# Image tokens: a plain load of query-point features in place of gathers, and two batches per block; feed-forward finish: loads one step ahead

## What was changed

The host lays out the four corner features of every query point as an array, and the kernel loads 128 x 8 KB of it per batch with one plain load, which takes the place of the eight query gathers. A block holds two batches; indices, weights and queries have two buffers each, written in turn, so that the copies at the end go. The second batch's features are loaded after the first batch's eighth tile. In the finish stage `ot`, `sx` and `x` have two buffers; attention outputs and `sx` are loaded in the block before the one that uses them, the first in a block of its own, and each block waits for its loads at its end.

```diff
-        idx = k.sb("idx", [128, TILES * POINTS], U32)
-        wgt = k.sb("wgt", [128, TILES, POINTS * 4])
-        q = k.sb("q", [128, TILES, C])
+        idx = k.sb("idx", [128, 2, TILES * POINTS], U32)
+        wgt = k.sb("wgt", [128, 2, TILES, POINTS * 4])
+        q = k.sb("q", [128, 2, TILES, C])
...
             @staticmethod
             def load(sp, b):
-                sp.dma_start(qidx[:], w["a_qidx"][bass.ds(b * 128, 128), :]).then_inc(s_i, 16)
+                sp.dma_start(gq[:].rearrange("p t k c -> p (t k c)"), w["a_qfeat"][bass.ds(b * 128, 128), :]).then_inc(s_i, 16)
                 sp.dma_start(first[:], w["a_first"][bass.ds(b * 128, 128), :]).then_inc(s_i, 16)
 
             @staticmethod
-            def gather(pool):
-                pool.wait_ge(s_i, 32)
-                for t in range(TILES):
-                    pool.indirect_dma_start(gq[:, t].rearrange("p k c -> p (k c)"), None, fmap,
-                                            bass.IndirectOffsetOnAxis(ap=qidx[:, t:t + 1], axis=0)).then_inc(s_gq, 16)
-
-            @staticmethod
-            def turn_features(pe):
-                pe.wait_ge(s_q, 1)
...
-                dve.wait_ge(s_gq, 16 * TILES)
+            def mix_features(dve, chain, r, to):
+                dve.wait_ge(s_i, 32 * (r + 1))
...
-        def batch(b, before, more):
-
-
+        def two_batches(b, before, more):
+
+
+            late = 1 if before else 0
+            inputs = 2 if more else 1
+            ALL = 2 * TILES
             with nc.Block() as block:
                 @block.sync
                 def _(sp):
-                    if more:
-                        Points.load(sp, b + 1)
+                    Points.load(sp, b + 1)
                     if before:
                         store(sp, b - 1, 1, s_late)
                     sp.wait_ge(s_v, HALF)
                     store(sp, b, 0, s_out)
-                    sp.wait_ge(s_out, 16)
-                    if before:
-                        sp.wait_ge(s_late, 16)
+                    sp.wait_ge(s_v, TILES)
+                    if more:
+                        sp.wait_ge(s_q, 1)
+                        sp.wait_ge(s_pt, 1)
+                        Points.load(sp, b + 2)
+                    store(sp, b, 1, s_late)
+                    sp.wait_ge(s_v, TILES + HALF)
+                    store(sp, b + 1, 0, s_out)
+                    sp.wait_ge(s_out, 32)
+                    sp.wait_ge(s_late, 16 * (late + 1))
 
                 @block.gpsimd
                 def _(pool):
-                    if more:
-                        Points.gather(pool)
-                    for t in range(GB, TILES):
-                        pool.wait_ge(s_m, t - GB + 1)
-                        gather(pool, t, idx)
-                    if more:
-                        pool.wait_ge(s_pt, 1)
-                        for t in range(GB):
-                            pool.wait_ge(s_m, t + TILES - GB + 1)
-                            gather(pool, t, next_idx)
-                        pool.wait_ge(s_gq, 16 * TILES)
+                    for r in range(2):
+                        for t in range(GB, TILES):
+                            pool.wait_ge(s_m, TILES * r + t - GB + 1)
+                            gather(pool, t, r)
+                        if r < inputs:
+                            pool.wait_ge(s_pt, r + 1)
+                            for t in range(GB):
+                                pool.wait_ge(s_m, TILES * (r + 1) + t - GB + 1)
+                                gather(pool, t, 1 - r)
                     for n in range(GB):
-                        pool.wait_ge(s_g[n], 16 * POINTS * (2 if more else 1))
+                        pool.wait_ge(s_g[n], 16 * POINTS * (2 + inputs))
...
 
-                    for t in range(TILES + 1):
-                        if t < TILES:
+                    for t in range(ALL + 1):
+                        r, at = t // TILES, t % TILES
+                        to = 1 - r
+                        if t < ALL:
                             weight(t)
-                        if more:
-                            if t == 2:
-                                Points.keep_features(dve, chain)
-                            elif t == 3:
-                                Points.gelu(dve, chain)
-                            elif t == 4:
-                                Points.corners(dve, chain)
-                            elif t == TILES:
-                                dve.wait_ge(s_pt, 1)
-                                take_over(dve, ((idx, next_idx), (wgt, next_wgt)))
+                        if r < inputs:
+                            if at == 2:
+                                Points.keep_features(dve, chain, r, to)
+                            elif at == 3:
+                                Points.gelu(dve, chain, r, to)
+                            elif at == 4:
+                                Points.corners(dve, chain, r, to)
                         if t >= 1:
                             score(t - 1)
-                            if more and t == TILES:
-                                take_over(dve, ((q, next_q),))
                             mix(t - 1)
-                        if more and t == 1:
-                            Points.mix_features(dve, chain)
-                        if more and t == 2:
-                            Points.hidden(dve, chain)
-                        if more and t == 3:
-                            Points.keep_hidden(dve, chain)
+                        if r < inputs:
+                            if at == 1:
+                                Points.mix_features(dve, chain, r, to)
+                            if at == 2:
+                                Points.hidden(dve, chain, r, to)
+                            if at == 3:
+                                Points.keep_hidden(dve, chain, r, to)
...
-        batch(0, False, True)
-        with nc.Fori(1, BATCH - 1) as b:
-            batch(b, True, True)
-        batch(BATCH - 1, True, False)
+        two_batches(0, False, True)
+        with nc.Fori(1, BATCH // 2 - 1) as i:
+            two_batches(2 * i, True, True)
+        two_batches(BATCH - 2, True, False)
...
-        x = k.sb("x", [128, NT, C])
-        sx = k.sb("sx", [128, NT, C])
-        ot = k.sb("ot", [NE * VS, NH, SEQ])
+        x = k.sb("x", [128, 2, NT, C])
+        sx = k.sb("sx", [128, 2, NT, C])
+        ot = k.sb("ot", [NE * VS, 2, NH, SEQ])
...
+        def load_attention(sp, b, slot):
+            for n in range(NH):
+                row = b * (G * VS) + n * (NE * VS)
+                sp.dma_start(ot[:, slot, n], att[bass.ds(row, NE * VS), :]).then_inc(s_ot, 16)
+            sp.dma_start(sx[:, slot, 0:8], sxn[bass.ds(b * SEQ, NIMG), :].rearrange("(t p) c -> p t c", p=128)).then_inc(s_ot, 16)
+            sp.dma_start(sx[0:TAIL, slot, 8], sxn[bass.ds(b * SEQ + NIMG, TAIL), :]).then_inc(s_ot, 16)
+
+        def load_rows(sp, b, slot):
+            sp.dma_start(x[:, slot, 0:8], h_in[bass.ds(b * SEQ, NIMG), :].rearrange("(t p) c -> p t c", p=128)).then_inc(s_x, 16)
+            sp.dma_start(x[0:TAIL, slot, 8], h_in[bass.ds(b * SEQ + NIMG, TAIL), :]).then_inc(s_x, 16)
+
+        with nc.Block() as block:
+            @block.sync
+            def _(sp):
+                load_attention(sp, 0, 0)
+                sp.wait_ge(s_ot, 96)
+        k.rewind()
+
+        def parts(b1, to, b2, of, b3=None, b_next=None):
 
 
             one, two = b1 is not None, b2 is not None
@@ -2031,17 +2040,16 @@
                 def _(sp):
                     if b3 is not None:
                         store(sp, b3, to)
+                    if b_next is not None:
+                        load_attention(sp, b_next, 1 - to)
                     if one:
-                        for n in range(NH):
-                            row = b1 * (G * VS) + n * (NE * VS)
-                            sp.dma_start(ot[:, n], att[bass.ds(row, NE * VS), :]).then_inc(s_ot, 16)
-                        sp.dma_start(sx[:, 0:8], sxn[bass.ds(b1 * SEQ, NIMG), :].rearrange("(t p) c -> p t c", p=128)).then_inc(s_ot, 16)
-                        sp.dma_start(sx[0:TAIL, 8], sxn[bass.ds(b1 * SEQ + NIMG, TAIL), :]).then_inc(s_ot, 16)
-                    if two:
-                        sp.dma_start(x[:, 0:8], h_in[bass.ds(b2 * SEQ, NIMG), :].rearrange("(t p) c -> p t c", p=128)).then_inc(s_x, 16)
-                        sp.dma_start(x[0:TAIL, 8], h_in[bass.ds(b2 * SEQ + NIMG, TAIL), :]).then_inc(s_x, 16)
+                        load_rows(sp, b1, to)
                     if b3 is not None:
                         sp.wait_ge(s_out, 32)
+                    if b_next is not None:
+                        sp.wait_ge(s_ot, 96)
+                    if one:
+                        sp.wait_ge(s_x, 32)
...
-        parts(0, 0, None, None)
-        parts(1, 1, 0, 0)
-        with nc.Fori(0, BATCH // 2 - 1) as i:
-            parts(2 * i + 2, 0, 2 * i + 1, 1, 2 * i)
```

(164 more changed lines are left out.)

10 lines of the change are left out of this document (removed).

## The computation

```python
# 16 images of 64 channels, 128 x 128; 1024 query points each, a fixed 32 x 32 grid
q_feat = bilinear_sample(feature_map, ref[:, :, None, :])[:, :, 0]     # fixed points: 4 corners each
queries = q_feat @ W_q.T
h = gelu(layer_norm(q_feat @ W_o1 + b_o1, ln_g, ln_b))
off = (h @ W_o2 + b_o2).reshape(B, Nq, NHEAD, 2) * OFFSET_SCALE
sampling_points = ref[:, :, None, :] + off * scale                     # 8 points a query, from the data
sampled = bilinear_sample(feature_map, sampling_points)
keys, values = sampled @ W_k.T, sampled @ W_v.T
attn = softmax(scores(queries, keys) / sqrt(dh))                       # 8 heads, over the 8 points
out = attn @ values
```

```python
gs = softmax(out @ gate_w + gate_b)                    # out: attention outputs, zeroed where sx == 0
mixed = sum over experts of out * gs
hn = layernorm(mixed + resid)
hx = relu(where(fx == 0, 0, fx @ fc1)); hx = where(fx == 0, 0, hx @ fc2)
hx = layernorm(hx + fx)
h = h + hx * softmax(hx @ fgate_w)
```

## Baseline

| what | before |
|---|---|
| measured, median of 3 | 13914.13 us (13909.86 to 13919.82) |
| the profiled execution's own time | 13911.96 us |
| its span | 13910.2 us |
| PE busy | 9279.1 us (67%) |
| DVE busy | 9125.2 us (66%) |
| ACT busy | 6907.8 us (50%) |
| POOL busy | 3876.4 us (28%) |
| mean granted TensorE clock | 0.755 of full speed |
| window 797.84 to 914.04 us (one batch of the image stage) | POOL busy 82.35 us (72 instructions), DVE 68.00 us, PE 57.97 us; DMA 84 GB/s |
| window 8880 to 9000 us (two blocks of the finish stage) | DVE busy 64.69 us, PE 44.83 us; DMA 32 GB/s |

### Its profile

One profiled execution on the slowest core, in us unless ns is written; L12 is line 12 of the kernel. 1 busy time (PEld: TensorE's weight loads), 2 busy tenths in 40 slices (PEclk: granted clock), 3 DMA queues, 4 the chain that ended last, 5 costly groups with the idle time before them and its releaser, 6 DMA issues. The chain is left out here.

```text
span 13910.2 us, 166639 instructions
## 1 busy us (share of the span) xinstructions
PE 9279.1 (67%) x55802; PEld 5819.1 (42%) x55802; DVE 9125.2 (66%) x16044; ACT 6907.8 (50%) x12024; POOL 3876.4 (28%) x7768
## 2 busy tenths in 40 slices
PE   4555544354454444569999889544499999998787
PEld 3444433233333333334444444344355555554333
DVE  4555544999999999446666666355566666665566
ACT  0000012888898888215555555211166666665444
POOL 6777730232232233330000000000022222222333
PEclk8777765555555555559999999655599999998899
DMA  2222210000000000232222222011000000000343
GB/s 76 84 84 84 84 42 5 3 3 4 3 3 4 3 3 3 67 76 38 38 38 38 35 39 35 25 28 28 22 5 6 6 5 5 6 5 10 72 83 72
DMA packets 496442, 439.98 MB, mean 32 GB/s; under 512 B 340081, under 2 KB 402199, under 8 KB 495335
## 3 DMA queue, kind: packets, MB, share of 16 engines
q1 hardware_dynamic: 440263, 279.91, 10.0%
q0 software_dynamic: 55456, 151.23, 3.7%
HBM read 347.13 MB, written 83.80 MB: 31 GB/s over the span
## 5 line engine op out<-in xcount | busy, mean ns | idle before, releaser
L1199 ACT ACTIVATE cs_junk_a<-cs_s,cs_cand 128x1056 bf16<-128x1056 f32 (+1 forms) x2080 | 2408.9, 1158 | 353.4 <-PEq L54 214.1
L2723 PE MATMUL es_ps_s<-es_qt,es_kz 128*128 128x352 f32 (+1 forms) x6912 | 2213.4, 475 | 94.9 <-issue 50.5
L1146 DVE TENSOR_SCALAR_CACHE_REDUCE cs_junk_d<-cs_s,cs_cand 128x1056 bf16<-128x1056 f32 x1664 | 2082.9, 1307 | 42.5 <-issue 25.0
L2637 DVE TENSOR_SCALAR_CACHE_REDUCE es_sc<-es_ps_s 128x1056 f32<-128x1056 f32 (+1 forms) x1152 | 1444.8, 1256 | 988.3 <-PE es_ps_s L2723 985.7
L1905 ACT ACTIVATE ds_pt<-ds_ps 128x512 f32<-128x512 f32 (+2 forms) x2624 | 1419.6, 567 | 1090.7 <-PE ds_ps L1824 708.7
L1694 DVE TENSOR_REDUCE ds_mx<-ds_ps 128x2 f32<-128x1024 f32 (+3 forms) x1536 | 1422.2, 954 | 665.1 <-PE ds_ps L1663 489.8
L2613 ACT ACTIVATE es_ex<-es_sc,es_nmax 128x1056 bf16<-128x1056 f32 (+1 forms) x1152 | 1352.7, 1174 | 967.2 <-DVE es_sc L2637 962.5
L2723 PEld LDWEIGHTS es_ps_s<-es_qt,es_kz 128*128 128x128 f32 (+1 forms) x6912 | 1281.5, 188 | 876.6 <-issue 175.1
L1820 PE MATMUL ds_ps<-ds_q,ds_ky 99*128 99x512 bf16 (+4 forms) x5376 | 1024.9, 269 | 159.0 <-issue 109.0
L465 PE MATMUL as_ps_t<-as_eye,as_m 128*128 128x128 f32 x4096 | 567.5, 305 | 708.5 <-DVE as_m L513 708.5
L1660 PE MATMUL ds_ps<-ds_ky,ds_q 96*128 96x512 bf16 (+3 forms) x3072 | 847.0, 338 | 91.1 <-DVE ds_mx L1694 39.9
(11 more groups left out here) (508 smaller groups left out, 17744.1 us busy)
## 6 DMA issues: line engine op xcount, KB each, us to landing
fs_gb_all<-gates_t SPq DMA_DIRECT2D x96, 704.0 KB, 10.4
ds_q<-qk SPq DMA_DIRECT2D x384, 132.0 KB, 3.8
attended<-ds_ot SPq DMA_DIRECT2D x256, 70.1 KB
hs_ot<-attended SPq DMA_DIRECT2D x64, 280.5 KB
ds_ky<-qk SPq DMA_DIRECT2D x384, 33.0 KB, 3.9
qk<-gs_hi SPq DMA_DIRECT2D x64, 165.0 KB, 2.1
qk<-gs_mid SPq DMA_DIRECT2D x64, 165.0 KB, 2.0
qk<-gs_lo SPq DMA_DIRECT2D x64, 165.0 KB, 2.0
```

Of the source, the lines that this page charges most:

```text
L1146: dve.tensor_scalar(junk_d[:, t], s[:, of, t], cand[:, of, t:t + 1], None, ALU.is_ge, ALU.add, accum_out=cnt[:, of, t:t + 1]).then_inc(s_c ...
L1199: act.activation(junk_a[0:n, t - ACT_TILES[0][0]], s[0:n, of, t], ACT.Sign, bias=cand[0:n, of, t:t + 1], scale=-1.0, accum_out=cnt[0:n, of ...
L2637: dve.tensor_scalar(sc[0:n, u % NB], ps_s[0:n, u % 2, :, 0:PART], -0.125, None, ALU.mult, ALU.min, accum_out=nmax[0:n, t, h:h + 1]).then_i ...
L2723: last = pe.matmul(ps_s[0:n, u % 2, j, 0:PART], kz[:, p % 2, hh, t // 3, 128 * (t % 3):128 * (t % 3) + n], qt[:, p % 2, j, :], start=True, ...
```

## Expected

GpSimd's gathers were taken to pace the image stage, and VectorE's load waits to be the finish stage's loss: 13914 - 232 - 164 = 13518 us, predicted as 13520 us, range 13450 to 13600 us.

## Measured

The kernel now needs 2.9% less time.

| what | before | after |
|---|---|---|
| median | 13911.99 us (13896.37 to 13919.82, 4 runs) | 13499.58 us (13494.64 to 13504.38, 4 runs) |
| ratio | | 0.9705, 95% interval 0.9688 to 0.9722 |
| span of the profiled execution | 13910.2 us | 13496.0 us |
| mean granted TensorE clock | 0.755 | 0.763 |

What follows compares the result with a forecast made beforehand.

Steps and rivals of the forecast that it cites:

- GpSimd sets the pace: Image-token stage: GpSimd's indirect gathers, 1.26 us apart, set the pace; one batch takes 116.2 us between first query gathers.
- The query gathers, 22.1 us a pair: Image stage: sixteen query gathers go per pair; 11.5 us gained in the second batch, only 10.6 in the first.
- The seam, 12.2 us a pair: Image stage: one seam between blocks, in which GpSimd stands still 12.2 us, goes per pair of batches.
- Held gathers, about 3 us a pair: Image stage: two more VectorE weightings fall among gathers, which then take up to 2.9 us, not 0.95; about 3 us lost.
- The load comes 2 us late: Image stage: 1 MB plain load takes about 15 us, wanted some 16 us into the block; may delay points 2 us.
- the image sum: Image stage: 29 us gained per pair after deductions, times eight pairs, 232 us.
- The finish stage, 164 us: Finish stage: 168 us of VectorE's 210.6 us load waits go, one more block costs about 4 us; net 164 us.
- The new block that loads the first rows: Finish stage: one block more costs about 4 us.
- The side that was argued against: Image stage: late 1 MB load costs over 26 us in each of 15 later batches, about 13930 us; slower, chance 0.02.

## Looking back

### Why the prediction was right

The change had two parts: in the image-token stage one plain load of the query points' features in place of eight gathers a batch, and two batches per block; in the feed-forward finish stage loads issued a block ahead into a second buffer. Measured were 13499.58 us after 13911.99, a ratio of 0.9705 (0.9688 to 0.9722); forecast were 13520.

**Main cause.** In the image stage GpSimd issues gathers without a pause, 1.26 us apart where nothing holds them, and stands still only at the seam of two blocks, so every gather and seam that goes comes off the time: 247 us. In the finish stage VectorE stood still at the head of every block until the block's own rows had landed: 168 us. With the finish stage put back the kernel took 13667.88 us, 168 us more than the changed one; with the plain load alone, 13753.99 us, 164 us less than before (13917.92 beside it); with the two-batch block alone, 83.5 us came off the stage. 163.9 and 83.5 us make 247.4 us of the measured 247.0.

**GpSimd sets the pace: right.** With eight gathers a batch added that nothing reads, while the features still came by the plain load, the kernel took 13623.56 us, 124 us more. So it is GpSimd's time, not earlier features, that was gained. What they cost was less than 15 times 11.5 us, as the step between gathers is 1.26 us, 10.1 us for eight, and some of it falls into the seam.

**The query gathers, 22.1 us a pair: nearly right.** Before the change the sixteen of a pair took 18.2 us busy and, as one more gap takes the place of the seam that goes, fifteen gaps of 0.3 us, 22.8 us. The step said that GpSimd would run into VectorE's sampling points in the first batch of a pair, 49.5 us after its first gather, and win only 10.6 us there. In one pair of the changed kernel it reached them 49.3 us after it, and they were ready 0.4 us earlier. The time was right, the cause only half so: the 32 gathers on the way, five of them held, take GpSimd those 49.3 us by themselves. After the start of the stage it waited for the points 3 times, 6.7 us in all.

**The seam, 12.2 us a pair: right.** Two waits of 12.2 us became one of 11.7, which is 12.8 us. The seam is ended by something else now: before, GpSimd waited for the list of indices and offsets to land; after, for the block's first weighting.

**Held gathers, about 3 us a pair: too small.** The 128 gathers of samples took 150.95 us in place of 146.15, so 4.8 us; 17 of them were held in place of 14. Two query gathers a pair were held as well before (2.41 and 2.43 us), and they are gone, so over all gathers of a pair 16 held ones became 17. A gather begun beside a weighting of 2.28 us took 2.88 us and ended 0.83 us after the weighting, where its neighbours took 0.95. The Trainium skill's page "SBUF — State Buffer", section "Who interferes with whom", has it that GpSimd shares its SBUF ports with VectorE, and that a VectorE instruction with two SBUF inputs, as this weighting is, contends with GpSimd where GpSimd reads SBUF. The trace agrees in that the gather is held; VectorE was not, with 2.27 to 2.33 us for every weighting. The same section says that a `tensor_tensor` did not stall a DMA of GpSimd; the indirect gathers of this case are stalled by one, and here the measurement decides.

**The load comes 2 us late: wrong.** This term stood on a load of 15 us, scaled from 10.4 us for 704 KB, and on VectorE wanting it 16 us into the block. The size was three times too large: where the trace shows the landing, the 1 MB load took 4.6 to 5.4 us, median 5.0, in 15 of 16 loads with gathers running beside, and in the changed kernel the first load was issued at 7.4 us and used at 12.4. The 16 us hold only for a block's first load, which VectorE used 15.1 to 19.6 us after its issue. The second load of a block, which the step left out, is used 6.7 to 8.1 us after its issue; a load of 15 us would have held VectorE there by 7 to 8 us. So the step erred twice, and the short load made up for what was left out: VectorE waited 3.4 us in all for the features, in 4 of the 15 later batches, each time for the second load of a block. The 2 us a pair were the largest term of the error of the image sum, 232 us forecast and 247 measured; the other terms nearly cancel: 22.8 + 12.8 - 4.8 = 30.8 us a pair, where 29 were summed and 30.7 measured.

**The finish stage, 164 us: right but for a term.** The 168 us of waits went whole; a block takes 59.4 to 59.9 us in place of 68.4 to 73.3. The new block that loads the first rows was put at 4 us, for which no row was given. It cost 0.6 us, since it takes the place of the same wait: from the stage's first load to the first use of the rows it is 8565.6 - 8537.3 = 28.3 us, and was 8814.82 - 8787.1 = 27.7. VectorE's waits for TensorE's transposes fell by 4.9 us as well, 175.0 to 170.1. The stage won 171.4 us.

**How near the sum came.** The image stage gave 15 us more than forecast and the finish stage 7 more, stages that no edit touches took 4 back, and the kernel before was 2 us faster in the median of four runs: 20 us under the forecast.

**The side that was argued against.** A load that lands over 26 us late in each batch would have eaten everything (26 us in 15 batches are 390 us, which makes 13908 and not the 13930 that was written). The longest wait for it in the steady part was 1.4 us.

### What to carry to other kernels

Find the engine whose timeline in a stage has no gaps but the seams, and price a change by what it takes from that engine and from the seams; an instruction there costs its whole step in the queue (here 1.26 us for a gather of 0.95). Indices that are known beforehand need no gather: the same megabyte by a plain load took no time of the pacing engine. For each load that takes a gather's place, read from its issue to its first use, and do so for every place where it is issued: here the first of a block had over 15 us and the second 6.7 to 8.1, and 5 us sufficed for both. Then look at when the other engine's result is needed, as the forecast did with the sampling points: here the two met within 0.4 us in the pair shown, and in two other pairs GpSimd had to wait 2.7 us for the points, so a longer gain on GpSimd in that batch would likely have stopped there.

### What was not expected

From the first load of the second layer's attention to the end, stages that no edit touches, it was 3955.8 us before, 3962.8 after, and 3940.5 in the kernel with two batches per block alone, whose 100 us of gain are 83.5 us in the stage and 15 us there. Nearly all of it lies in the second layer's attention, 2898.5, 2904.9 and 2881.5 us. There TensorE was busy 2637.73, 2644.73 and 2618.64 us for the same 10032 matmuls, VectorE 1761.99, 1762.01 and 1762.07 us, and the mean granted clock, from the traces' clock records, was 0.925, 0.923 and 0.931 of full speed. So the difference goes with TensorE's granted clock. It cannot be put down to the builds: each has one traced execution, and the times of one kernel lie up to 40 us apart (13653.97 to 13694.5 us with the finish stage put back). A difference of under 20 us in a kernel of this length is better read from the stage in the trace than from the total.

Two parts that each save GpSimd's time added up to within 0.4 us in the stage, which is in part luck, as two traces of the same image stage differed by 3.8 us. It is also a balance of two effects that do not add up. The held gathers cost 151.0 us for 128 with the plain load alone (2 times 75.52), 148.44 with the two-batch block alone and 150.95 with both, 146.15 before: apart 4.9 and 2.3 us, together 4.8 and not 7.2. And the seam that the two-batch block takes away is worth 12.2 us by itself, but only 11.1 once the plain load is there.
